# A recommendation tower: chunk 0 spread by matmuls, weights in pieces, a stacked last tile, and x0 in an external output

**Profiler page.** The page is one execution under the profiler, slowest core; times in us unless marked ns, Lnnn a source line. Parts: engine busy times, 40 slices in busy tenths (PEclk is TensorE's granted clock), DMA queues, the critical chain, the costliest instruction groups (busy, mean ns, idle before and its releaser), DMA issues.

```text
span 368.9 us, 5454 instructions; the slowest of 8 cores (364.8 to 368.9 us)
## 1 busy us (share of the span) xinstructions
PE 323.0 (88%) x1884; PEld 293.7 (80%) x1884; DVE 231.5 (63%) x198; ACT 154.8 (42%) x266; POOL 276.5 (75%) x214
## 2 busy tenths in 40 slices
PE   0006478599999999999999999999999999999997
PEld 0005357499999999999999999999999999999985
DVE  1002263676777868686868686868686886868510
ACT  0021051427272727272727272727272636354313
POOL 2776046756989898989898989898989693939630
PEclk9999579699999999999999999999999999999999
DMA  3169999999999998989799989998989899800000
GB/s 100 13 172 238 231 210 229 234 230 227 229 216 232 209 215 165 226 166 225 144 225 197 220 154 226 189 234 166 223 171 227 169 223 205 189 1 2 1 2 0
DMA packets 36962, 63.99 MB, mean 173 GB/s; under 512 B 22299, under 2 KB 25980, under 8 KB 36806
## 3 DMA queue, kind: packets, MB, share of 16 engines
q1 hardware_dynamic: 33506, 59.49, 73.4%
q10 hardware_dynamic: 868, 3.48, 3.5%
q0 software_dynamic: 2560, 0.66, 3.0%
HBM read 62.58 MB, written 1.03 MB: 172 GB/s over the span
## 4 chain that ended last, share of the span: by engine, by line
PE 81%; DMA 11%; POOL 3%; issue 3%; SPq 1%; ACT 0%; DVE 0%; DVEq 0%
PE z L523 18%; PE z L513 11%; PE z L530 10%; PE z_odd L523 9%; PE z_even L523 9%; PE z_even L530 5%; PE z_odd L530 5%; PE z L542 5%; DMA xh<-x_rows 4%; DMA x_rows<-emb 3%; PE z_even L542 3%; PE z_odd L542 2%; POOL emb L329 2%; DMA emb<-in_table_dram,rows_sb 2%; DMA ids_sb<-in_ids_dram 2%
## 5 line engine op out<-in xcount | busy, mean ns | idle before, releaser
L346 POOL TENSOR_TENSOR low<-prod,high 128x768 fp32r<-128x768 f32 (+1 forms) x128 | 197.0, 1559 | 55.7 <-ACT high L415 54.8
L415 ACT ACTIVATE high<-prod 128x768 fp32r<-128x768 f32 (+1 forms) x128 | 91.2, 734 | 90.8 <-DVE prod L474 90.3
L474 DVE TENSOR_TENSOR prod<-xh,xk 128x1280 f32<-128x1280 f32 x64 | 92.0, 1482 | 35.4 <-ACT xk L368 30.2
L523 PE MATMUL z<-prod,w_whole 128*128 128x256 f32 x320 | 82.6, 390 | 8.4 <-ACT direct L368 5.8
L329 POOL DMA_INDIRECT emb<-in_table_dram,rows_sb x80 | 77.8, 972 | 15.4 <-issue 12.3
L523 PEld LDWEIGHTS z<-prod,w_whole 128*128 128x128 f32 x320 | 57.8, 196 | 14.6 <-ACT direct L368 6.0
L513 PE MATMUL z<-prod,w_sb 117*128 117x256 f32 (+1 forms) x224 | 55.8, 391 | 8.2 <-DVE prod L474 8.2
L474 DVE TENSOR_TENSOR prod<-xh,xk_odd 128x1280 f32<-128x1280 f32 x32 | 46.3, 1484 | 14.7 <-POOL low L346 7.4
L530 PE MATMUL z<-high,w_high 128*128 128x256 f32 x160 | 54.1, 363 | 0.0
L474 DVE TENSOR_TENSOR prod<-xh,xk_even 128x1280 f32<-128x1280 f32 x32 | 46.5, 1485 | 10.6 <-POOL low L346 7.4
L513 PEld LDWEIGHTS z<-prod,w_sb 117*128 117x128 f32 (+1 forms) x224 | 41.9, 197 | 13.6 <-issue 8.6
(11 more groups left out here) (63 smaller groups left out, 332.9 us busy)
## 6 DMA issues: line engine op xcount, KB each, us to landing
xh<-x_rows SPq DMA_DIRECT2D x128, 320.0 KB, 10.0
pair<-x_rows SPq DMA_DIRECT2D x48, 273.0 KB
x_three<-x_rows SPq DMA_DIRECT2D x48, 39.0 KB
emb<-in_table_dram,rows_sb POOLq DMA_INDIRECT x80, 7.8
xh<-in_w_dram ACTq DMA_DIRECT2D x2, 640.0 KB, 8.3
w_whole<-in_w_dram ACTq DMA_DIRECT2D x1, 1280.0 KB, 17.9
wt_sb<-in_W_top_dram SPq DMA_DIRECT2D x2, 512.0 KB, 14.2
x_rows<-emb SPq DMA_DIRECT2D x16, 32.0 KB, 2.9
```

What stands on the lines that cost most here:

```text
L346: pool.tensor_tensor(low_sub(s), prod_sub(s), high_sub(s).bitcast(F32), ALU.subtract).then_inc(s_low, 1)
L415: act.activation(high_sub(s), prod_sub(s), ACT.Copy).then_inc(s_high, 1)
L474: dve.tensor_tensor(prod_tiles(n), one, other.unsqueeze(1).broadcast_to([rows, many, W]), ALU.mult).then_inc(s_prod, 1)
L523: pe.matmul(acc, w_whole[:, whole_at(g.layer, g.part) + at, :], prod_tiles(n)[:, SPLIT[g.part] + at, :], start=first, stop=False)
```

**Old kernel.**

| | before |
|---|---|
| time, median of 3 runs | 371.67 us (370.18 to 372.47) |
| time of the profiled execution | 370.71 us |
| its span, slowest core | 368.9 us |
| PE, DVE, ACT, POOL busy | 323.0, 231.5, 154.8, 276.5 us |
| granted TensorE clock, mean | 0.972 |
| moved by DMA | 63.99 MB, 173 GB/s over the span |
| first store of looked-up rows issued | 15.6 us |
| first layer-0 matmul (L513) | 42.24 us, after 8.20 us of waiting for the products |
| low parts on GpSimd (L346) | 128, 1559 ns each |

**Computes.**

```python
x0 = xk = e                                   # (batch, 39, 16)
for idx, (W, b) in enumerate(params):         # W: (39, k, 128), k = 39, 64, 64
    z = einsum('bhd,bkd,hks->bsd', x0, xk, W) + b[None, :, None]
    z = relu(z)
    if idx != 2:
        xk = z[:, :64, :]
        direct.append(z[:, 64:, :])
    else:
        direct.append(z)
logit = sum(concatenate(direct, axis=1), axis=-1)
h = concatenate([logit, dense_ctx], axis=1)
h = relu(h @ W_top1 + b_top1)
h = relu(h @ W_top2 + b_top2)
y = h @ W_top3
```

**Change tried.**

- Chunk 0 no longer goes through DRAM: its looked-up rows are placed on VectorE, gathered by matmuls into z1, split into a high and a low part (`x0_two`) and spread by matmuls with 0/1 matrices (`pick_pair`, `pick_xh`) to PSUM; ScalarE copies the `xh` tiles of chunk 0 from there (`fill`).
- The weights are loaded in eight pieces on the SP queue, each after an earlier one has landed; `w_high` and `w_low` of layer 2 are made after layer 1 of chunk 0.
- TensorE runs small matmuls before (WARM) and after (BRIDGE) layer 0 of chunk 0.
- The last tile of each layer holds one field only. Its upper 64 partitions now carry the same products again; `high` is zero below, so `low` holds the whole product below and the rest above. One matmul by w_high and one by w_low on it replace three.
- Only 15 lookups are issued at once; then one follows each of the first 16 low parts, after that five in eight.
- Layer 0 of chunk 2 stands between two halves of layer 2 of chunk 0. Layer 1 of chunk 0 is read out before the first `high` copy of chunk 1.
- The weights of the top layers reuse `xh` slots and are loaded late. x0_rows is an external output.

```diff
-SPLIT_TILES = [(layer, part * GT + at) for layer in (1, 2) for part in range(PARTS) for at in range(SPLIT[part])]
-WHOLE_TILES = [(layer, part * GT + at) for layer in (1, 2) for part in range(PARTS) for at in range(SPLIT[part], GT)]
+SPLIT_TILES = [(layer, (part + 1) * GT - SPLIT[part] + at) for layer in (1, 2) for part in range(PARTS) for at in range(SPLIT[part])]
+WHOLE_TILES = [(layer, part * GT + at) for layer in (1, 2) for part in range(PARTS) for at in range(GT - SPLIT[part])]
...
+FILLS = PARTS * GT // 2
...
-GATHER_FIRST = 4
-WARM = 16
+GATHER_FIRST = 15
+UNDER_WAY = [LOOKUPS, 2, 2]
+GATHER_EACH = 16
+WARM = 24
+BRIDGE = 20
...
+        after = [Group(0, c + 1, part) for part in range(len(PARTS0))] if c + 1 < CHUNKS else []
+        if c == 1:
+            order += [Group(2, 0, part) for part in range(2)] + after + [Group(2, 0, part) for part in range(2, PARTS)]
+        else:
+            order += after + [Group(2, c - 1, part) for part in range(PARTS if c else 0)]
...
-        x0_rows = nc.dram_tensor("x0_rows", (CHUNKS * XROWS * W,), F32, kind="Internal")
+        x0_rows = nc.dram_tensor("x0_rows", (CHUNKS * XROWS * W,), F32, kind="ExternalOutput")
...
+        fill_ps = [b[:, 0:2 * W] for b in (x0_ps, z1, xk1, z2[0], z2[1], xk2[0], xk2[1])]
+        FILL_BANK = [0, 1, 2, 3, 4, 5, 6, 0, 3, 4]
+        FIRST_FILLS = 3
+        first_pairs = late[0:ROWS0, 0:T0 * W].rearrange("p (t w) -> p t w", w=W)
...
+        def halves(part):
+            many = GT - is_stacked(part)
+            pieces = [(0, 0, 2 * part * GT, GT), (HALF, 0, (2 * part + 1) * GT, many)]
+            return pieces + [(HALF, many, 2 * part * GT + many, 1)] * (many < GT)
...
+            def load_stage(i, part):
+                first, last = i * SPLITS, (i + 1) * SPLITS - 1
+                if part == 0:
+                    sp.dma_start(stage[i][:, 0:GT], w12[:, first:first + GT, :]).then_inc(s_stage[i][0], 16)
+                    return
+                sp.dma_start(stage[i][:, GT:SPLITS - 1], w12[:, first + GT:last, :]).then_inc(s_stage[i][1], 16)
+                for lo in (0, HALF):
+                    sp.dma_start(stage[i][lo:lo + HALF, SPLITS - 1:SPLITS], w12[0:HALF, last:last + 1, :]
+                                 ).then_inc(s_stage[i][1], 16)
+            def load_whole(i, part):
+                at = slice(i * WHOLES + part * GT, i * WHOLES + (part + 1) * GT)
+                sp.dma_start(w_whole[:, at, :], w12[:, 2 * SPLITS + at.start:2 * SPLITS + at.stop, :]
+                             ).then_inc(s_whole[i][part], 16)
+            sp.wait_ge(s_first[0], 16)
+            load_stage(0, 0)
+            sp.wait_ge(s_w0, 32)
+            load_stage(0, 1)
+            sp.wait_ge(s_stage[0][0], 16)
+            load_whole(0, 0)
+            sp.wait_ge(s_stage[0][1], 3 * 16)
+            load_whole(0, 1)
+            sp.wait_ge(s_whole[0][0], 16)
+            load_stage(1, 0)
+            sp.wait_ge(s_whole[0][1], 16)
+            load_stage(1, 1)
+            sp.wait_ge(s_stage[1][0], 16)
+            load_whole(1, 0)
+            sp.wait_ge(s_stage[1][1], 3 * 16)
+            load_whole(1, 1)
...
-            store_x0(0)
-            for c in range(AHEAD):
+            store_x0(1)
+            for c in range(1, AHEAD):
                 load_pair0(c)
-                store_x0(c + 1)
+                sp.wait_ge(s_x0col, 1)
                 if c == AHEAD - 1:
                     sp.wait_ge(s_wlow, PIECES)
                 for part in range(PARTS):
+                    if part == PARTS // 2:
+                        store_x0(c + 1)
                     load_xh(c, part)
...
-            at = GATHER_FIRST * LOOKUPS
+            at = GATHER_FIRST
             for s in range(len(SUBS)):
                 pool.wait_ge(s_high, s + 1)
+                if s == 0:
+                    pool.wait_ge(s_fillps, FILLS)
+                    pool.wait_ge(s_hzero, 1)
                 if s >= LOWS:
                     pool.wait_ge(s_lowsum, s - LOWS + 1)
                 pool.tensor_tensor(low_sub(s), prod_sub(s), high_sub(s).bitcast(F32), ALU.subtract).then_inc(s_low, 1)
-                if at < N_LOOKUPS and s % (2 * PARTS) < LOOKUPS:
+                if at < N_LOOKUPS and (s < GATHER_EACH or s % (2 * PARTS) < LOOKUPS):
                     look_up(at)
                     at += 1
...
+            def fill(i):
+                act.wait_ge(s_fillps, i + 1)
+                act.activation(xh[:, 0:PARTS].rearrange("p s t w -> p (s t w)")[:, 2 * i * W:2 * (i + 1) * W],
+                               fill_ps[FILL_BANK[i]], ACT.Copy).then_inc(s_fill, 1)
+            def split_weights(i):
+                act.wait_ge(s_stage[i][0], 16)
+                act.wait_ge(s_stage[i][1], 3 * 16)
                 act.activation(w_high[:, piece(i), :], stage[i], ACT.Copy).then_inc(s_whigh, 1)
+            act.activation(high[0:HALF, :, MAX_SPLIT, :], sel_sb[0:HALF, 0:1].unsqueeze(2).broadcast_to([HALF, HIGHS, W]),
+                           ACT.Copy).then_inc(s_hzero, 1)
+            act.wait_ge(s_x0col, 1)
+            act.activation(x0_two[:], z1[0:PAIRED, 0:W], ACT.Copy).then_inc(s_x0high, 1)
+            act.wait_ge(s_spread, 1)
+            act.activation(x0_three[0:ROWS0, 0, :], x0_ps[0:ROWS0, 0:W], ACT.Copy).then_inc(s_three0, 1)
+            for i in range(FIRST_FILLS):
+                fill(i)
+            split_weights(0)
...
+                    if n == first_of(1, 1):
+                        activate1(0)
                     act.wait_ge(s_prod, n + 1)
                     if s >= HIGHS:
                         act.wait_ge(s_main, SUBS[s - HIGHS] + 1)
                         act.wait_ge(s_low, s - HIGHS + 1)
-                    act.activation(high_sub(s), prod_sub(s), ACT.Copy).then_inc(s_high, 1)
+                    both = SPLIT[g.part] - is_stacked(g.part)
+                    if is_stacked(g.part):
+                        act.activation(high_sub(s)[HALF:P, both, :], prod_sub(s)[HALF:P, both, :], ACT.Copy)
+                    act.activation(high_sub(s)[:, 0:both, :], prod_sub(s)[:, 0:both, :], ACT.Copy).then_inc(s_high, 1)
                 for c in range(CHUNKS):
-                    if c and n == first_of(0, c) - 3:
+                    if c and n == first_of(0, c) - (3 if c > 1 else 1):
                         copy_x0(c)
                     if n == min(last_of(0, c) + LAG, first_of(1, c) - 1):
                         activate0(c)
-                    if n == min(last_of(1, c) + LAG + 2, first_of(2, c) - 1):
+                        if c == 0:
+                            for i in range(FIRST_FILLS, FILLS):
+                                fill(i)
+                    if c == 0 and n == last_of(1, 0):
+                        split_weights(1)
+                    if c and n == min(last_of(1, c) + LAG + 2, first_of(2, c) - 1):
                         activate1(c)
                     if n == min(last_of(2, c) + LAG + 2, len(GROUPS) - 1):
                         activate2(c)
...
+            def place(n):
+                rows = P if n < LOOKUPS - 1 else RW * lookups(0)[-1][1]
+                dve.wait_ge(s_first[n], 16)
+                dve.tensor_tensor(placed[0:rows, n, :].rearrange("p (b d) -> p b d", d=D),
+                                  emb[0:rows, n, :].unsqueeze(1).broadcast_to([rows, RW, D]),
+                                  own_row[0:rows].unsqueeze(2).broadcast_to([rows, RW, D]), ALU.mult
+                                  ).then_inc(s_placed, 1)
...
-                for at in range(SPLIT[g.part]):
+                for at in range(SPLIT[g.part] - is_stacked(g.part)):
...
-                                   low_sub(s)[:, at, :], start=False,
-                                   stop=g.part == PARTS - 1 and at == SPLIT[g.part] - 1)
+                                   low_sub(s)[:, at, :], start=False, stop=False)
+                if is_stacked(g.part):
+                    mm = pe.matmul(z_of(g.layer, g.chunk), w_low[:, split_at(g.layer, g.part) + at, :],
+                                   low_sub(s)[:, at, :], start=False, stop=True)
...
+            def spread(dst, picked):
+                return pe.matmul(dst, picked, x0_two[:], start=True, stop=True)
+            def fill(i):
+                for at in range(2):
+                    t = 2 * i + at
+                    mm = spread(fill_ps[FILL_BANK[i]][:, at * W:(at + 1) * W], pick_xh[:, t * P:(t + 1) * P])
+                mm.then_inc(s_fillps, 1)
+            pe.wait_ge(s_ident, 2)
             for _ in range(WARM):
-                pe.matmul(z1[:], w_high[:, 0, :], w_high[:, 0:4, :], start=True, stop=True)
+                pe.matmul(xk1[:, 0:P], ident[:], ident[:], start=True, stop=True)
+            pe.wait_ge(s_pick, 2)
+            pe.wait_ge(s_sel, SEL_PARTS)
+            for n in range(LOOKUPS):
+                pe.wait_ge(s_placed, n + 1)
+                rows = P if n < LOOKUPS - 1 else RW * lookups(0)[-1][1]
```

(100 more changed lines are left out.)

134 lines of the change are left out of this document (85 added, 49 removed).

**Estimate beforehand.** Transfers were taken to bound the start and TensorE the rest; minus 19 by the end of layer 1 of chunk 2 and 3.1 us from the last tile made 371.7 minus 22, about 350 us, range 343 to 358.

**Outcome.** Faster: a run takes 5.9% less time than it did.

The changed kernel takes 349.11 us (348.47 to 349.88, 4 runs) where the kernel before takes 370.93 us (369.29 to 372.47, 4 runs) beside it: a ratio of 0.9413, 95% interval 0.9363 to 0.9464, so 21.8 us less. One of the four runs of the kernel before with its weights at the start, further down, took 403.81 us with the cores of one die at a clock of 0.85 to 0.91; it is in that kernel's median and left out of its ratio.

What follows compares the result with a forecast made beforehand.

Steps and rivals of the forecast that it cites:

- The bytes were sized as the mechanism: At the start, about 3 MB leave a queue that moves 221 GB/s there, some 13 us.
- stacked tile: Last tile of each layer: one split matmul fewer per layer and chunk, 0.235 us a chunk, 3.1 us over what remains.
- early readout: Layer 1 of chunk 0: its readout no longer waits behind chunk 1's products; no size of its own.
- the start is bound by transfers: Kernel before: chunk 0's rows stored from 15.6, first multiplication at 42.24; layer 1 of chunk 1 behind a 13.73 us xh transfer.
- First layer-0 matmul near 21 us: Chunk 0: its first layer-0 matmul was put near 21 us, where its first multiplication stood at 42.24.
- Layer 1 of chunk 1 ending near 57 us: After the last xh landing of chunk 1 near 50, layer 1 ends near 57 instead of 78.97: minus 22.
- GpSimd's pace in the first 16 groups: Low part plus lookup: about 2.7 us a group, 43 us; layer 1 of chunk 2 ends near 78.5, not 97.66: minus 19.
- just keeps up: Later chunks: GpSimd needs about 18.1 us a chunk (eight lows, five lookups) against TensorE's 18.45.
- the 22 us: Gain forecast at the end of layer 1 of chunk 1: near 57 where it was 78.97.
- The other side: x_rows as external output read more slowly, at an estimated 150 GB/s: whole kernel about 395 us; slower by over 1%: 0.02.

**Why the prediction was right in its sum and wrong in some of its steps.**

The forecast was 350 us, 22 less than before; 349.11 us was measured, 21.8 less than the 370.93 beside it. The sum is right; how it came about is not as forecast in several of its steps.

**Main cause.** Chunks 0 and 1 start earlier. Of the 22.1 us by which the slowest core's span shrank, 19.6 are there at layer 0 of chunk 4; layer 0 of chunk 1 begins at 38.1 us instead of 56.6 (medians over the cores), 18.5 earlier. Two things make that start, as far as the runs show. First, chunk 0's looked-up rows reach VectorE's products by matmuls out of SBUF: 5.2 us pass from the placing of the rows (9.69) to the products (14.93). Through DRAM it takes 12.8 us even with all weights landed: in the kernel before with its weights issued at the start they are there by 17.5, and chunk 0 is stored from 17.78 and multiplied from 30.62. Second, the weights of layers 1 and 2 use queues that were nearly idle before, and what comes after them goes out sooner:

```profile
10.00:20.00 10.00, 0.00 (x0) 0.00 (x0) 0.00 (x0) 0.00 (x0) 7.57 (x10) 1.00 0.17 12
```

That row is the kernel before: 12 GB/s from 10 to 20 us, against 172 in the changed kernel, which issues its first weights at 9.6. Chunk 1's store is issued at 23.27 us instead of 28.42, and its pair loads at 28.83 instead of 42.79, as the store before took 12.2 us to land in a full queue.

In the changed kernel, starting chunk 0's placing 6.9 us later cost 6.2 us; TensorE's clock had fallen to 1.2 GHz by then, so layer 0 of chunk 0 came 8.3 us later. Issuing the first weights 10.0 us later cost 10.6 us; that held back chunk 1's store and pair load too, and layer 0 of chunk 1 waited for that load. So neither lead is slack.

**The bytes were sized as the mechanism, and that step failed.** The forecast put some 13 us to 3 MB that leave a queue of 221 GB/s. The kernel before without chunk 0's 2.6 MB of xh loads took 2.8 us less; with the weights issued at the start, 3.9 less; with both, 9.3 less. At layer 0 of chunk 3, by the medians over the cores, the three came 5.1, 7.2 and 8.5 us earlier: even there 2.6 MB bring less than half of their 11.6 us. The time of the slowest core shows less than the medians where one core lags: with the early weights it lost 5.6 us of its lead between chunks 2 and 4. From both edits to the changed kernel it is 12.2 us more, of which the stacked tile, the early readout and the layer-0 weights behind the ids account for some 6.7 (2.9, 1.9 and 1.9, each undone alone in the changed kernel).

The step also said that the start is bound by transfers up to chunk 0's first product, which is so, but it had not seen one of the ways: in the kernel before VectorE sat 6.86 us in front of a memset of weight padding (until 40.5), waiting for the last weight transfer, which its products did not need. No run took the memset away by itself. At most 5.7 us of the slowest core's start can be its price, and with the weights landed early it was done by 17.5 while the products waited for their pair load until 30.6.

**First layer-0 matmul near 21 us:** 16.30 us. The forecast named only the 15.6 us at which the kernel before stores chunk 0's rows. With the layer-0 weights behind the ids and not beside them, GpSimd's first lookup starts at 3.48 us instead of 8.07 on the slowest core (3.4 to 3.7 instead of 5.0 to 8.1 over the cores), and chunk 0's five lookups have landed by 11.0. Putting those weights back beside the ids took 1.9 us more, with layer 0 of chunk 1 2.8 us later; the runs of the two kernels nearly touch (349.64 and 349.88).

**Layer 1 of chunk 1 ending near 57 us:** 56.53 us, but not for the reason given. Its products ran back to back from 46.09 us (four in 5.68 us), when ScalarE had read out layer 0 (46.00), so they did not wait for the xh loads, whose last landing the forecast had put near 50 as the thing to wait for. Ahead of that lie chunk 0's own chain and chunk 1's pair load (TensorE stood idle for 3.5 us before layer 0 of chunk 1 at 39.80, as VectorE waited for that load). Two errors offset each other: chunk 0 was 5 us earlier than thought, and its chain to chunk 1 was longer, 21.6 us where it had been 17.7, so the 57 us were met in part by luck. On that chain stand 6.25 us of fill-in matmuls on TensorE, issued while ScalarE copied chunk 0's xh tiles and VectorE made the products of layer 1.

**GpSimd's pace in the first 16 groups,** each low part followed by a lookup: 2.7 us a group was right. Between the starts of the low parts at 48.86 and 78.83 lie eleven groups, 2.72 us each. Layer 1 of chunk 2 ended by 77.29, where 78.5 was said: 20.4 us earlier than before, not 19. That GpSimd "just keeps up" afterwards was a little too kind: from layer 0 of chunk 3 to chunk 4 TensorE took 19.44 us instead of 18.45, about 1.0 us lost, a low part being the last thing waited for. From there on to the top layers the two traces differ by 232.58 less 230.06, 2.5 us, where twelve chunks of 0.235 us would be 2.8: it keeps up. The sum of the slowest core closes by this: 20.4 less 0.8 at chunk 3 (19.44 against 18.69) and 2.5 behind chunk 4 are the 22.1 us of its span.

**The stacked tile, 3.1 us for 13 chunks:** undoing it in all 16 cost 2.9 us, with runs from 1.6 to 4.1 us above the changed kernel's median. The 2.5 us of the twelve chunks in the two traces agree with it.

**The early readout** of layer 1 of chunk 0 was counted inside the 22 us; putting it back behind chunk 1's products cost 1.9 us. TensorE's wait for it was 5.8 us in the kernel before and its three variants, and is 2.5 us now.

**The other side, an external output read more slowly (150 GB/s, a value that no row gave):** with an internal tensor the changed kernel takes 349.02 us, so no effect shows.

What stays open: chunk 0's way past DRAM was only delayed, never undone by itself, and the weights' time only together with chunk 1's rows. The moved layer 0 of chunk 2, the fewer lookups at the start, the later top-layer weights and the fill-in matmuls were not tried by themselves. The last could matter, as the changed kernel lost less to the clock: layer 1 of chunk 1 took 8.57 us at a granted clock of 0.82 where it had taken 10.08 at 0.74.

**What to carry to other kernels.**

Look at what an in-order engine has in front of its first product: here a small memset waited for a large transfer, and everything behind it waited too (no run priced it alone). In a start that is a chain of landings, do not turn bytes into time by the queue's rate: 2.6 MB at the rate of the full queue were 11.6 us, and leaving them out gave 2.8. Compare the median core with the slowest: a lead of 7 us on most cores was 3.9 in the measured time, since one core lost it. A tile that is half padding can carry the second half of a split product and save a matmul.

**What the runs showed of the hardware.**

- The ids of chunk 0 (5 KB) landed 3.7 to 5.8 us after their issue on the eight cores of the kernel before, with 0.82 MB of layer-0 weights issued on another queue at the same time, and 2.0 to 2.3 us after it in the changed kernel, with the same weights behind them on the same queue; with the weights put back on the other queue it was 3.9 to 5.3 us. The Trainium skill, page "DMA: Bandwidth & Descriptors", section "Queues, rings and completion order", says that each DMA engine takes turns between queues by packets and works through one queue's ring in order. The landing times agree with that.
- One weight transfer of 1280 KB took 17.9 us to land when it was issued at 22.6 beside loads and stores, and 12.9 when the kernel before issued it at 4.5, at the start; in four pieces of 320 KB, each issued after an earlier piece had landed, the median was 3.4 us. The pieces went out at other times and beside other transfers, so this is not the effect of their size alone.
- After 8 us without work TensorE ran ten matmuls in 4.56 us, at a granted clock of 0.50, that took 2.38 us, at 1.00, when it had been kept busy until 0.7 us before.
- A 24 KB store of looked-up rows, issued at 29.4 when the queues of the kernel before were full (236 GB/s over the next 12 us), took 12.2 us to land, against a median of 3.8 us over the sixteen stores of that size.
